# First attention's output projection as three rounded products, with a low part written by VectorE

### What is the reference?

```python
q = (x @ Wq + bq).reshape(B, T, H, HD)            # B=4, T=256, H=16, HD=128
k = (x @ Wk + bk).reshape(B, T, HKV, HD)          # HKV=4
v = (x @ Wv + bv).reshape(B, T, HKV, HD)
...
scores = jnp.einsum('bgjtd,bjsd->bgjts', q, k) * scale
scores = jnp.where(mask[None, None, None], scores, -jnp.inf)
wei = jax.nn.softmax(scores, axis=-1)
out = jnp.einsum('bgjts,bjsd->bgjtd', wei, v)
out = out.transpose(0, 3, 1, 2, 4).reshape(B, T, H * HD)
return out @ Wo + bo                              # Wo: (2048, 256)
```

### Which lines change?

For the first layer, Wo is split once into a high part (ScalarE copy to F32R) and a low part (GpSimd subtraction), in four groups of four heads: two while the first batch is projected, two in steps 3 to 8. ScalarE's copy of a head's output now writes F32R; VectorE subtracts it from the PSUM tile into `outT_lo`, in program order after the row maxima of the newest head and before the reciprocal. The tensor engine's `output` does three F32R products per 128 rows in place of one F32 product. The next head's value product now waits for VectorE's subtraction (`outT_ready`).

```diff
-        outT = sb("outT", [P, 2, T])
+        outT = sb("outT", [P, 2, T], F32 if gated else F32R)
+        outT_lo = None if gated else sb("outT_lo", [P, 2, T], F32R)
...
                 def output(n):
                     b, h = n // HQ, n % HQ
                     pe.wait_ge(outT_ready, n + 1)
-                    if n == 0:
+                    if n == 0 and gated:
                         w.wait_o(pe)
                     if h == 0 and b >= 1:
                         pe.wait_ge(y_read, b)
+                    if not gated and n < HQ and h % 4 == 0:
+                        pe.wait_ge(wo_low, h // 4 + 1)
                     for i in range(TPB):
-                        m = pe.matmul(b_y[:, i * C:(i + 1) * C], outT[:, n % 2, i * P:(i + 1) * P], w.wo[:, h, :],
-                                      start=(h == 0 and i == 0), stop=(h == HQ - 1), skip_group_check=True)
+                        o = outT[:, n % 2, i * P:(i + 1) * P]
+                        if gated:
+                            terms = ((o, w.wo[:, h, :]),)
+                        else:
+                            terms = ((o, w.wo_hi(h)), (o, w.wo_lo[:, h, :]),
+                                     (outT_lo[:, n % 2, i * P:(i + 1) * P], w.wo_hi(h)))
+                        for z, (o, wo) in enumerate(terms):
+                            m = pe.matmul(b_y[:, i * C:(i + 1) * C], o, wo, start=(h == 0 and i == 0 and z == 0),
+                                          stop=(h == HQ - 1 and z == len(terms) - 1), skip_group_check=True)
                     m.then_inc(y_done, 1)
...
+                def wo_high_part(z):
+                    w.wait_o(act)
+                    act.activation(w.wo_hi4(z), w.wo[:, 4 * z:4 * z + 4, :], ACT.Copy).then_inc(wo_high, 1)
...
+                    if not gated and k in (NQ - 1, NQ + 1):
+                        wo_high_part((k - NQ + 1) // 2)
...
-                        act.activation(outT[:, (n - 3) % 2, :], b_out[:, 0:T], ACT.Copy).then_inc(outT_ready, 1)
+                        act.activation(outT[:, (n - 3) % 2, :], b_out[:, 0:T], ACT.Copy).then_inc(outT_hi_ready, 1)
+                    if not gated and n in (3, 7):
+                        wo_high_part(2 + n // 4)
...
                     for b in x_at(n):
                         low_part(b)
+                    if not gated and 3 <= n < NH + 3:
+                        a = n - 3
+                        dve.wait_ge(outT_hi_ready, a + 1)
+                        dve.tensor_tensor(outT_lo[:, a % 2, :], b_out[:, 0:T], outT[:, a % 2, :].bitcast(F32),
+                                          ALU.subtract).then_inc(outT_ready, 1)
...
+                def wo_low_part(z):
+                    pool.wait_ge(wo_high, z + 1)
+                    pool.tensor_tensor(w.wo_lo[:, 4 * z:4 * z + 4, :], w.wo[:, 4 * z:4 * z + 4, :],
+                                       w.wo_hi4(z).bitcast(F32), ALU.subtract).then_inc(wo_low, 1)
...
+                    if not gated and k in (NQ, NQ + 2):
+                        wo_low_part((k - NQ) // 2)
...
+                    if not gated and n in (4, 8):
+                        wo_low_part(1 + n // 4)
```

More of the change, by code:

```diff
@@ L155, in attention_stage @@
         probT = sb("probT", [P, 2, 384])
-        outT = sb("outT", [P, 2, T])
+        outT = sb("outT", [P, 2, T], F32 if gated else F32R)
+        outT_lo = None if gated else sb("outT_lo", [P, 2, T], F32R)
+        wo_high, wo_low, outT_hi_ready = sem("wo_high"), sem("wo_low"), sem("outT_hi_ready")
         nmx = sb("nmx", [P, 4, 2])
@@ L1975, in decoder @@
         kth = sb("kth", [P, NT, 8])
+        cm.early_at = next_address(nc)
         cm.early = early = sb("early", [P, 1024])
@@ L2143, in decoder @@
             w0.wo, w0.bo = wo0, brow[:, 3072:3072 + C]
+            w0.wo_lo = nc.alloc_sbuf_tensor_at("wo0_lo", [P, HQ, C], F32R, offset=cm.wA_at + 4 * 6144)
+            wo0_hi = nc.alloc_sbuf_tensor_at("wo0_hi", [P, 12, C], F32R, offset=cm.w1_hi_at + 6 * PART)
+            wo0_hi_last = nc.alloc_sbuf_tensor_at("wo0_hi_last", [P, 4, C], F32R, offset=cm.early_at)
+            w0.wo_hi4 = lambda z: wo0_hi[:, 4 * z:4 * z + 4, :] if z < 3 else wo0_hi_last[:, :, :]
+            w0.wo_hi = lambda h: wo0_hi[:, h, :] if h < 12 else wo0_hi_last[:, h - 12, :]
             w0.bias = brow
```

### What did one profiled run look like?

How to read it: one execution, slowest core, us unless ns; L and a number is a source line. 1 busy time by engine, 2 the same in 40 slices (tenths; PEclk the granted TensorE clock), 3 DMA queues, 4 the chain that set the end, 5 groups by cost and what they waited for, 6 DMA issues and landing times. The chain is left out here.

```text
span 1180.7 us, 16557 instructions
## 1 busy us (share of the span) xinstructions
PE 1056.1 (89%) x5276; PEld 826.6 (70%) x5276; DVE 716.5 (61%) x1651; ACT 536.5 (45%) x1396; POOL 502.8 (43%) x582
## 2 busy tenths in 40 slices
PE   8779999999699996899999987779999998978995
PEld 3458888888555553677777765568877877866784
DVE  2687685845487874577787566646276276273434
ACT  3235555566366664222222333545555555544324
POOL 1445343423200101346877764668187186283000
PEclk9999999999799998999999998979999999999998
DMA  7000000000300000566341201000000002000001
GB/s 246 1 0 2 2 1 1 1 1 2 101 1 1 1 1 18 132 200 189 94 112 54 72 1 72 1 0 1 1 1 2 1 1 107 4 1 1 1 1 36
DMA packets 37454, 43.22 MB, mean 37 GB/s; under 512 B 20373, under 2 KB 31574, under 8 KB 36728
## 3 DMA queue, kind: packets, MB, share of 16 engines
q1 hardware_dynamic: 37368, 42.16, 12.0%
HBM read 40.98 MB, written 1.18 MB: 36 GB/s over the span
## 5 line engine op out<-in xcount | busy, mean ns | idle before, releaser
L700 POOL TENSOR_SCALAR L_prob<-L_prob,L_rinv 128x128 f32<-128x128 f32 (+1 forms) x256 | 110.0, 443 | 189.9 <-DVE L_rinv L601 189.0
L460 ACT ACTIVATE L_prob<-bank,L_nmx 128x128 f32<-128x128 f32 (+1 forms) x256 | 105.0, 419 | 27.8 <-DVE L_nmx L597 27.6
L276 PE MATMUL bank<-w_hi,L_xh 128*128 128x512 f32 x192 | 90.9, 474 | 18.0 <-DVE L_xl L524 12.4
L1076 ACT ACTIVATE M_silu<-bank 128x512 f32<-128x512 f32 x52 | 31.1, 598 | 161.7 <-PE bank L1047 161.7
L1095 POOL TENSOR_TENSOR M_silu_w<-M_silu,M_spread 128x512 f32<-128x512 f32 x48 | 65.5, 1365 | 67.8 <-issue 29.4
L695 POOL TENSOR_TENSOR L_q_rot<-L_t_cos,L_t_sin 128x512 f32<-128x512 f32 x40 | 51.2, 1280 | 97.7 <-DVEq L573 97.7
L499 ACT ACTIVATE L_probT<-bank 128x384 f32<-128x384 f32 x128 | 62.5, 488 | 65.7 <-PE bank L338 63.4
L928 DVE TENSOR_REDUCE X_mx<-bank 128x2 f32<-128x512 f32 x128 | 80.2, 682 | 19.6 <-PE bank L858 19.6
L338 PE MATMUL bank<-ident,L_prob 128*128 128x128 f32 x384 | 65.4, 280 | 25.9 <-POOL L_prob L700 25.9
L909 ACT ACTIVATE X_probT<-bank 128x512 f32<-128x512 f32 x128 | 68.2, 606 | 37.3 <-PE bank L867 37.1
L276 PE MATMUL bank<-w_lo,L_xh 128*128 128x512 f32 x192 | 78.8, 410 | 0.0
(11 more groups left out here) (305 smaller groups left out, 2903.9 us busy)
## 6 DMA issues: line engine op xcount, KB each, us to landing
M_spread<-comb_rows SPq DMA_DIRECT2D x16, 384.0 KB, 3.6
wA<-in_L_attn_w_qkv SPq DMA_DIRECT2D x4, 1280.0 KB, 11.6
M_spread<-comb_rows SPq DMA_DIRECT2D x16, 256.0 KB, 5.2
raw_g<-in_L_ffn_wg SPq DMA_DIRECT2D x16, 192.0 KB, 3.2
raw_u<-in_L_ffn_wu SPq DMA_DIRECT2D x16, 192.0 KB, 3.9
raw_d<-in_L_ffn_wd SPq DMA_DIRECT2D x8, 384.0 KB, 5.0
ffn_raw<-in_L_ffn_W SPq DMA_DIRECT2D x3, 1024.0 KB, 7.5
wA<-in_L_attn_Wq SPq DMA_DIRECT2D x4, 512.0 KB, 7.8
```

The costliest lines, as they stand in the source:

```text
L276: m = pe.matmul(b_proj[u % 2][:, :], x[:, kc, i * P:(i + 1) * P], ww, start=(kc == 0 and z == 0), stop=(kc == KC - 1 and z == 2))
L460: m = act.activation(prob[:, n % 3, c0:c1], b_score[n % 2][:, c0:c1], ACT.Exp, bias=nmx[:, n % 4, i:i + 1], scale=-1.0, accum_out=rsum[:, ...
L700: m = pool.tensor_scalar(prob[:, n % 3, c0:c1], prob[:, n % 3, c0:c1], rinv[:, n % 4, i:i + 1], 1.0, ALU.mult, ALU.mult)
```

### How long did it take before?

| what | value |
|---|---|
| time, median of 3 (lowest to highest) | 1180.95 us (1179.84 to 1184.26) |
| the profiled execution's own time / its span | 1182.51 / 1180.7 us |
| tensor engine busy over the span, matmul / weight loads | 1056.1 / 826.6 us |
| VectorE, ScalarE, GpSimd busy over the span | 716.5, 536.5, 502.8 us |
| 150 to 180 us: busy time of PE, DVE, ACT, POOL | 30.00, 23.98, 15.78, 14.16 us |
| 270 to 300 us (last batch): the same | 28.26, 13.31, 20.16, 10.57 us |
| first layer's output projection (L361): matmul records, mean of one | 256, 380 ns |

### What was expected?

The tensor engine was taken as the bound in the first attention; loop 18 us, less 7.5 us gained by the products, plus 3 us for layer norms, gave 13.5 us more: 1194 us, range 1183 to 1204.

### Faster or slower?

Run time went up by 1.9%.

The changed kernel takes 1204.72 us (median of 4 runs, 1201.49 to 1208.59) against 1182.61 us before in the same comparison (4 runs): a ratio of 1.019, 95% interval 1.0158 to 1.0222. It is 22 us slower. The profiled execution took 1208.59 us, the longest of the four; its span is 1206.8 us.

The account below looks back on a forecast made before the run.

Parts of the forecast that it names:

- The loop: VectorE's low part before the reciprocal, last batch and between batches: about 0.8 us more per head, 22 heads, about 18 us.
- The gain of the products: TensorE's output projection: six rounded products for four F32 passes, 0.18 us less per head, 42 heads, about 7.5 us.
- The layer norms: Stretches where VectorE also does layer norms and has nearly no room left: 3 us added.
- Splitting the weights is mostly hidden: Splitting Wo into high and low parts: claimed mostly hidden, with no time added to the sum.
- The opposite case: Last batch: VectorE's detour hidden too by a head more of lag, all 64 heads gain 0.18 us, about 1170 us; faster: 0.08.

### Why was the prediction right in direction and too small?

**The main cause.** The kernel became 22 us slower mainly because VectorE's low part of an older head's output stood in program order ahead of the reciprocal of the newest head. The reciprocal thereby waited for ScalarE's copy, and the copy for the value product, which stands behind the transposes in TensorE's order, and these wait for GpSimd's normalising by the reciprocal of the step before: a closed loop, 3.12 us per head wherever no q/k/v projection fills it, against 2.50 us before. With the reciprocal placed ahead of the low part and nothing else altered the kernel took 1183.6 us, against 1204.72 for the change and 1182.02 for the kernel before. With the low part alone, on the old F32 products and with no weight split, it took 1202.75 us. The tensor engine's granted clock has no part in this loop: over 270 to 300 us, with no projection, it was 1.00 in both kernels.

**The loop.** This loop was forecast, step by step, at about 0.8 us more per head on 22 heads, 18 us. Both factors were off and offset each other, so the closeness of the product is luck. It was 0.62 us: I had counted 1.73 us from the weight loads of the transposes to the end of the copy, but in the loop loads and transposes start together and it is 1.61 us, and the reciprocal starts 0.34 us after the low part does, not 0.42. And it was 30 heads, which together lost 17.3 us: of the 14 projection steps in each of the first three batches the last two hold no tensor-engine instructions, so that steps 12 to 15 are empty, where I had counted two.

**The gain of the products.** The claim was 0.18 us less per head by six rounded products, on 42 heads, 7.5 us. Per head it was 0.16 (4.33 to 4.17 us), since the six products started 0.11 to 0.12 us apart. But only 22 heads with projection gained, 4.1 us in all: most of the other 20 stood in the loop or were held up at the layer norms and the weight split. With VectorE's low part left out the kernel took 1173.8 us, 8 us less than before. That this is near the forecast 7.5 us is luck again: in its trace the 22 heads gained 3.4 us, and the 30 heads without projection 3.8 us.

**The layer norms.** Three microseconds were added for VectorE running out of room while it also does the layer norm of the batch before; four heads at two places lost 4.8 us. Without the low part they lost nothing. At the first of the two places VectorE has 4.6 us of layer-norm work within 9 us. Presumably the slack that used to take it up was spent by the 0.42 us a head; no run separates this from the waits that the low part brings. Exchanging the reciprocal and the low part does not mend this: 3.8 us were left.

**The step that failed: "Splitting the weights is mostly hidden".** The prediction gave it no time and no reason, and GpSimd was in fact busy for only 43% of the span before. But GpSimd works in order: its subtraction of 1024 columns took 2.39 us, and the normalising that TensorE needed next stood behind it. In the profiled execution this cost 4.7 us at three heads, up to 1.6 us of it by a lower clock of the tensor engine. Leaving out the two groups split in steps 3 to 8 made the kernel 4.8 us faster in the medians (1199.88 us). The cost is tied to the low part: without that, and with the same split, the three heads took 1.7 us more than three of their neighbours at 4.17 us, and 5.2 us more in the change.

From the forecast sum of 13.5 us to the 24.3 us that the profiled executions differ by from the first head to the last, the split adds 4.7 us, the overrated gain 3.4, the layer norms 1.8 and four heads that the forecast did not treat apart, mostly the last two, 1.6, while the loop takes off 0.7. The medians differ by 22 us, and the time lies 0.7 us past the end of the forecast range at 1204: with the split hidden, at 1199.88 us, it would have been inside. The opposite case, a low part hidden in the last batch too, so that all 64 heads gain, did not occur; with the reciprocal first the low part is in fact mostly hidden there.

### What carries over to other kernels?

When an instruction is added to an engine that works in order, look at what stands behind it, not only at the engine's spare time: here a pass of 0.42 us cost 21 us more ahead of a reciprocal on which the next head hung than behind it (1204.7 and 1183.6 us). Put work that waits for an older item behind work on which the newest item waits, and follow the hand-overs round until they close, since here the length of that loop (3.12 us), not any engine's busy time, set the pace. One-time work of 2 us on a half-idle engine need not be hidden when it stands in front of a piece that is needed in every round: here two such subtractions cost 4.8 us.

### What did the runs show of the hardware?

While GpSimd subtracted two SBUF tiles for 2.39 us, from 95.90 to 98.29 us, a VectorE product of two SBUF tiles that started at 96.97 lasted 1.87 us; without the late subtractions it lasted 0.73 us in the same step. GpSimd's normalising behind the subtraction, in turn, lasted 1.79 us rather than 0.82. The Trainium skill, SBUF — State Buffer, section "Who interferes with whom", states that a VectorE instruction with two SBUF inputs contends with a GpSimd instruction that reads SBUF, and calls the port pair that the two share an exclusive lock. These lengths agree in the main: a wait of 1.32 us for the end of the subtraction and then 0.73 us of its own would make 2.05 us, and the product lasted 1.87.

In the profiled execution of the change TensorE's wait of 1.88 us was followed by a stretch at a lower granted clock (busy time of each engine, then the granted clock, the third value from the end):

```profile
96.00:100.00 4.00, 2.23 (x12) 1.63 (x10) 3.63 (x6) 1.38 (x5) 4.00 (x3) 1.00 0.00 0
100.00:104.00 4.00, 3.89 (x19) 3.56 (x20) 2.81 (x8) 1.68 (x6) 2.12 (x4) 0.67 0.00 0
```

The mean of 0.67 over 100 to 104 us means that part of it ran at 1.2 rather than 2.4 GHz, and the next head, head 4, took 5.77 us there. In the kernel with the reciprocal ahead of the low part a wait at the same place (head 3 took 6.42 us) was followed by no such stretch, and head 4 took 4.17 us:

```profile
96.00:100.00 4.00, 2.05 (x12) 1.48 (x10) 3.63 (x5) 1.36 (x5) 4.00 (x4) 1.00 0.00 0
100.00:104.00 4.00, 3.92 (x25) 3.51 (x26) 2.88 (x8) 1.68 (x6) 2.07 (x4) 1.00 0.00 0
```

So up to 1.6 us of what the weight split cost in that one execution is the clock's. Why the clock fell in one and not in the other stays open.
